# A memset behind each scatter on GpSimd, and the first weight loads ahead of the first row loads, in a gated cross-attention and mixture-of-experts kernel

## The chip, the cores and the metric

One core of a Trainium2 chip. The metric is the device time of one execution in microseconds, lower is better; the median of the runs counts. Five engines run side by side: TensorE (PE, matrix products), VectorE (DVE), ScalarE (ACT), GpSimd (POOL) and SyncE (SP, which here only issues DMAs). Each engine takes its own instructions in order and they meet at semaphores.

## The reference, cut to what matters

```python
x = x + tanh(g_xattn) * cross_attention(layernorm(x), ctx)        # 32 x 128 tokens of 128, 16 heads, 120 keys
t = layernorm(x)                                                  # 4096 tokens
scores = t @ gate_w + gate_b                                      # 8 experts
top_vals, top_idx = top_k(scores, 2)
p = softmax(top_vals)
h = relu(t @ w1[e] + b1[e])                                       # 128 -> 512
y = h @ w2[e] + b2[e]                                             # 512 -> 128
x = x + tanh(g_ffn) * sum over the token's two experts of p * y
```

Each token needs only its two experts. The kernel sorts token rows by expert in HBM and computes full tiles of 256 rows of one expert.

## The kernel before

The 32 batches are 8 groups of 4. Attention goes in rounds, one batch a round (`round_(k)`, k = 0 to 31), and the rounds 32 to 37 that follow finish the last groups. All engines have their own `round_(k)`, and the order of their work is written out by hand from one plan (`PLAN`, `entries_of`). Two rounds or so behind its attention, each group goes through layernorm, gate and routing on DVE; `posu` then holds the row of each token and choice in the HBM buffer `zs`, which is sorted by expert.

On POOL, `scatter(F, part, parts)` writes the rows of group F into `zs` by indirect DMAs, eight for each group, two for each part. `scatter_out(b, i)` writes 128 result rows `yo` of the experts into the HBM buffer `res`, by indices `dpos`. Both kinds stand in POOL's program in a fixed order: in each of the rounds 32 to 37 first the scatters into `zs` that are due (group 6 in rounds 33 to 36, two a round; group 7, all eight, in round 37), in round 34 also the layernorm of group 7, then two (round 32) or four scatters of result rows.

The experts' tiles come in two blocks: block 0 has the 16 tiles that are surely full after 6 groups, block 1 has 23 tiles with the rest. When a block's groups are counted, DVE writes its table `tab`: for each tile its expert and its first row in `zs`. Of each tile PE does two half steps (`first_product`, L748: hidden layer of half the columns) and two `y_step` (L770: second product of 128 rows, L776: transposes of rows to come). 48 half steps of block 0 are in the rounds 32 to 37, and the rest of block 0 and then block 1 follow behind the rounds.

SP loads each tile's weights (`load_w`, L538: 578 KB into one of NW = 4 buffers `wbuf`) and rows (`load_z`, L551: 132 KB into one of NZ = 6 buffers `zin`). `load_w(n)` waits for tile n - 4 to be done; `load_z` of a block's first tile waits for the table and for all scatters of the block's groups into `zs`. Its loop goes over the tiles in order, and lets rows lead by six tiles and weights by four, in turn; the bound `known` holds it to the present block until the rounds of the plan are used up, which is the case from tile i = 12 of block 0:

```python
while z_next < min(N0[b] + i + NZ, known) or w_next < min(N0[b] + i + NW, known):
    if z_next < min(N0[b] + i + NZ, known):
        load_z(z_next)
        z_next += 1
    if w_next < min(N0[b] + i + NW, known):
        load_w(w_next)
        w_next += 1
```

DVE's `yo` has ten tiles of buffers; DVE waits with a tile's result until the scatters of ten tiles earlier have landed. At the end SP waits for all scatters into `res`, loads both results of each token, DVE and ACT weigh and add them, and the output is stored.

Of the kernel before, what the change touches and what calls it, by code (L numbers as in the profile page):

```python
# [13 lines left out]
B, LQ, D = 32, 128, 128  # L14
# [4 lines left out]
GB = 4  # L19
# [24 lines left out]
NB = len(SB)  # L44
# [3 lines left out]
TH = TS // 128  # L48
# [11 lines left out]
NW = 4  # L60
# [5 lines left out]
NTAB = 13  # L66
# [19 lines left out]
SUBS = [2 * TH * (n + 1) for n in NTB]  # L86
# [39 lines left out]
def rows_out(i):  # L126

    return i - TH if i >= TH else None
# [33 lines left out]
def tile_of(n):  # L162

    b = max(b for b in range(NB) if N0[b] <= n)
    return b, n - N0[b]
# [63 lines left out]
def at(group, per_group, k):  # L229

    return group * per_group + k


def wait(eng, sem, value):

    if value > 0:
        eng.wait_ge(sem, value)


def build(nc, x, ctx, mask, g_x, g_f, wq, bq, wk, bk, wv, bv, wo, bo, gate_w, gate_b, w1, b1, w2, b2,  # L240
          ident, sel, iota, hmask, out):
    with ExitStack() as es:
        def sb(name, shape, dt=F32):
            return es.enter_context(nc.sbuf_tensor(name, shape, dt))

        def ps(name):
            return es.enter_context(nc.psum_tensor(name, [128, 512], F32))

        def sem(name):
            return es.enter_context(nc.semaphore(name))  # L250
# [118 lines left out]
        yg = sb("yg", [128, NYG, UB, 2, D])  # L369

        spare = sb("spare", [128, 1])

        Sb = [ps(f"S{g}") for g in range(NHG)]
        Tb = ps("T")
# [45 lines left out]
        table_step = sem("table_step")  # L420
# [11 lines left out]
        dsum_done = sem("dsum_done")  # L432
        y_out = [sem(f"y_out{r}") for r in range(NYO)]
        yg_in = [sem(f"yg_in{r}") for r in range(NYG)]
        comb_first = sem("comb_first")
        weighed = sem("weighed")
        comb_done = sem("comb_done")
# [26 lines left out]
        def ready(eng, *key):  # L464

            eng.wait_ge(e_ready, ENTRY[key] + 1)
# [33 lines left out]
        def _(sp):  # L500
# [32 lines left out]
            def load_w(n):  # L533

                b, i = tile_of(n)
                wait(sp, yo_done, TH * (n - NW + 1))
                e = sp.value_load(tab[0:1, b, 1, i:i + 1], min_val=0, max_val=NE - 1)
                sp.dma_start(wbuf[:, n % NW, :], wpk[bass.ds(e, 1)].squeeze(0)).then_inc(w_in[n % NW], 16)  # L538

            def load_z(n):  # L540

                b, i = tile_of(n)
                if i == 0:
                    sp.wait_ge(table_step, NTAB * (b + 1))
                    for q in range(2):
                        sp.wait_ge(scat[q], 16 * 2 * GB * ((LAST[b] + 1 - q) // 2))
                if n >= NZ:
                    c, j = tile_of(n - NZ)
                    sp.wait_ge(zt_done, ZT_THROUGH[STEP_OF_ROWS[c, TH * j + TH - 1]])
                row = sp.value_load(tab[0:1, b, 0, i:i + 1], min_val=0, max_val=ROWS - TS)  # L550
                sp.dma_start(zin[:, n % NZ, :, :], zs[bass.ds(row, TS)].rearrange("(h p) d -> p h d", p=128)  # L551
                             ).then_inc(z_in[n % NZ], 16)
# [13 lines left out]

            sp.wait_ge(wpk_done, N_WPK)
            w_next = z_next = 0
            for b in range(NB):
                for i in range(NTB[b]):  # L570
                    known = N0[b + 1]
                    if b + 1 < NB and ROUND_OF.get((b, 2 * TH * (i + 1) - 1), NEVER) > GB * (LAST[b + 1] + 1) + 1:
                        known = N0[b + 2]
# [7 lines that stand above are left out]
# [360 lines left out]
        def _(pool):  # L941
            def rstd(mv, r, done, G):

                nc.gpsimd.tensor_tensor(r[:, 0, :], mv[:, :, 1], eps4[:], ALU.add).then_inc(done, 1)
                pool.wait_ge(done, at(G, 2, 1))
                nc.gpsimd.tensor_tensor(r[:, 1, :], r[:, 0, :], mhalf4[:], ALU.pow).then_inc(done, 1)  # L946

            def normalise(dst, G, mv, r, done, r_done):
                pool.wait_ge(r_done, at(G, 2, 2))
                for i in range(GB):  # L950
                    ins = nc.gpsimd.tensor_scalar(dst[:, i, :], batch_x(G, i), mv[:, i, 0:1], r[:, 1, i:i + 1],  # L951
                                                  ALU.subtract, ALU.mult)
                ins.then_inc(done, 1)

            def masked_keys(G):

                freed(pool, "K", G)
                if G >= 2:
                    pool.wait_ge(s_ready, NP * (G - 1))
                for j in range(HG):  # L960
                    ins = nc.gpsimd.tensor_scalar(Kb[:, G % 2, j, :], Kt[:], hm[:, j:j + 1], None, ALU.mult)  # L961
                ins.then_inc(kb_done, 1)

            def residual_base(G):

                if G >= 1:
                    freed(pool, "PROJ", G - 1)
                nc.gpsimd.tensor_tensor(xb[:], group_x(G), bo_sb[:].unsqueeze(1).broadcast_to((128, GB, D)),
                                        ALU.add).then_inc(xb_done, 1)

            def behind_sums(k):

                if 1 <= k <= B:
                    pool.wait_ge(pv_done, k)

            def scatter(F, part, parts):

                if part == 0:
                    if F == 0:
                        pool.wait_ge(zs_clear, 16)  # L980
                    pool.wait_ge(z2_done, F + 1)
                    pool.wait_ge(route_step, at(F, ROUTE, R_POS))
                for i in range(GB):
                    for k in range(2):
                        if (2 * i + k) * parts // (2 * GB) != part:
                            continue
                        nc.gpsimd.indirect_dma_start(  # L987
                            out=zs, out_offset=bass.IndirectOffsetOnAxis(ap=posu[:, F, k, i:i + 1], axis=0),
                            in_=z2[:, F % 2, i, :], in_offset=None).then_inc(scat[F % 2], 16)

            def scatter_out(b, i):

                q = rows_out(i)
                if q is None:
                    return
                n, h = N0[b] + q // TH, q % TH
                pool.wait_ge(yo_done, TH * N0[b] + q + 1)
                nc.gpsimd.indirect_dma_start(  # L998
                    out=res, out_offset=bass.IndirectOffsetOnAxis(ap=dpos[:, n % NDP, h:h + 1], axis=0),
                    in_=yo[:, n % NYO, h, :], in_offset=None).then_inc(y_out[n % NYO], 16)  # L1000

            def round_(k):
                G, p = divmod(k, GB)
                F, parts = SCATTERS[p]
                if p == 2 and 0 <= G - 1 < NG:
                    pool.wait_ge(ln2_step, at(G - 1, 2, 2))
                    rstd(mv2, rstd2, rstd2_done, G - 1)
                    if G >= 3:
                        pool.wait_ge(scat[(G - 1) % 2], 16 * 2 * GB * ((G - 1) // 2))
                    normalise(z2[:, (G - 1) % 2, :, 0:D], G - 1, mv2, rstd2, z2_done, rstd2_done)  # L1010
                if 0 <= G + F < NG and G + F + 1 not in LAST:
                    for part in parts:
                        behind_sums(k)
                        scatter(G + F, part, GB)
                if G - 1 in LAST:
                    for part in LAST_SCATTERS[p] if G < NG else range(GB) if p == 1 else ():
                        behind_sums(k)
                        scatter(G - 2, part, GB)
                if p == 2 and G + 1 < NG:
                    masked_keys(G + 1)  # L1020
                if p == 3 and G + 2 < NG:
                    pool.wait_ge(ln1_step, at(G + 2, 2, 2))
                    rstd(mv1, rstd1, rstd1_done, G + 2)
                    ready(pool, "Z", G + 1)
                    normalise(z1, G + 2, mv1, rstd1, z1_done, rstd1_done)
                if p == 3 and G < NG:
                    residual_base(G)
                for b, j in PLAN.get(k, []):
                    if j % 2:
                        scatter_out(b, j // 2)  # L1030

            nc.gpsimd.memset(eps4[:], EPS)
            nc.gpsimd.memset(mhalf4[:], -0.5)
# [26 lines left out]
            for b in range(NB):  # L1060
                for j in range(PLANNED[b], SUBS[b]):
                    if j % 2:
                        scatter_out(b, j // 2)

        @block.vector
        def _(dve):
# [382 lines left out]
```

## Time and profile before

| | |
|---|---|
| median of 3 runs | 470.88 us (470.21 to 473.05) |
| profiled execution | 470.7 us, its span 468.9 us, mean granted clock 0.952 |
| PE busy | 407.8 us (87%) |
| POOL busy | 271.9 us (58%) |
| DVE, ACT busy | 292.8 us (62%), 268.5 us (57%) |
| scatters into `zs` (L987) | 64, mean 993 ns |
| scatters into `res` (L998) | 78, mean 958 ns |
| weight loads into `wbuf` | 39 of 578.0 KB |
| row loads into `zin` | 39 of 132.0 KB, median 3.3 us to landing |

Times in rows are microseconds from the start of the span unless marked ns. A DMA's row on POOL is the time that the engine works on it, and a row on SP the time in its queue; the data land later. Granted clock 1.00 is TensorE at 2.4 GHz, 0.50 at 1.2 GHz; a stretch with both lies between. Attention ends at about 278 us, the expert stage runs from there to 444 us, and the weighing of results takes the rest.

### The profile page before, as it was taken

The page shows a single profiled execution, that of the slowest core. Times are in us where ns is not written, and L with a number is a line of the kernel's source. Part 1 is how long each engine was busy: PE and PEld are TensorE (multiplying, and loading weights), DVE is VectorE, ACT ScalarE, POOL GpSimd, SP SyncE. Part 2 cuts the span into 40 slices and gives each one's busy share as a digit, 9 for nine tenths or more (in the row PEclk, how much of TensorE's full clock was granted, in tenths as well). Part 3 has the DMA queues.
Part 4 walks back from the last instruction along what each step waited for, and adds up shares of the span by engine and source line. Part 5 has one row for each costly group of instructions (what it writes and reads, how often), then busy time and mean ns, then how long its engine had stood idle before and what let it go on. Part 6 is the DMA issues. An engine that isn't in the chain of part 4 may idle for free.

```text
span 468.9 us, 12339 instructions
## 1 busy us (share of the span) xinstructions
PE 407.8 (87%) x4299; PEld 328.3 (70%) x4299; DVE 292.8 (62%) x1042; ACT 268.5 (57%) x816; POOL 271.9 (58%) x297
## 2 busy tenths in 40 slices
PE   1799999998999999999998768999979999999800
PEld 1467777767676767677676556999868999999700
DVE  1758788887988978978878852535512333333257
ACT  1378787877686777777774622344423444444344
POOL 8855048089498497695881630687775545545600
PEclk9999999999999999999999865999989999999965
DMA  3999999920000000000000045577667677776278
GB/s 84 233 297 413 412 408 320 157 74 14 19 19 19 21 13 25 14 26 13 27 21 12 23 122 180 178 231 227 207 177 252 193 235 232 231 222 203 91 251 291
DMA packets 48153, 72.54 MB, mean 155 GB/s; under 512 B 8053, under 2 KB 32637, under 8 KB 48093
## 3 DMA queue, kind: packets, MB, share of 16 engines
q1 hardware_dynamic: 43549, 62.32, 43.6%
q0 software_dynamic: 4544, 9.45, 5.7%
q8 instruction: 35, 0.57, 0.5%
q14 instruction: 25, 0.20, 0.1%
HBM read 41.83 MB, written 34.66 MB: 163 GB/s over the span
## 4 chain that ended last, share of the span: by engine, by line
PE 50%; POOL 19%; DVE 11%; issue 7%; ACT 5%; DMA 5%; SPq 2%; POOLq 0%; ACTq 0%; DVEq 0%
PE U L748 7%; PE S L770 7%; POOL zs L987 6%; PE O L770 6%; POOL Kb L961 6%; PE T L748 6%; ACT P L842 4%; PE S L636 4%; POOL z L951 4%; PE S L646 3%; PE O L676 3%; PE U L654 3%; PE O L686 2%; DVE orec L1119 2%; PE E L628 2%
## 5 line engine op out<-in xcount | busy, mean ns | idle before, releaser
L842 ACT ACTIVATE P<-S,nmax 128x120 f32<-128x120 f32 x512 | 135.8, 412 | 56.8 <-DVE nmax L1098 56.8
L998 POOL DMA_INDIRECT res<-yo,dpos x78 | 74.7, 958 | 72.0 <-DVE yo L1268 62.6
L987 POOL DMA_INDIRECT zs<-z,posu x64 | 63.5, 993 | 66.1 <-DVE posu L1184 47.1
L1098 DVE TENSOR_REDUCE nmax<-S 128x4 f32<-128x480 f32 x128 | 75.0, 649 | 14.9 <-PE S L646 9.3
L636 PE MATMUL S<-mb_r,I_r 128*128 128x480 f32 x128 | 61.4, 484 | 7.9 <-ACT P L842 6.1
L879 ACT ACTIVATE H<-U,wbuf 128x256 f32<-128x256 f32 x82 | 34.4, 470 | 52.7 <-PE U L748 52.6
L879 ACT ACTIVATE H<-T,wbuf 128x256 f32<-128x256 f32 x74 | 31.0, 470 | 48.7 <-PE T L748 48.7
L951 POOL TENSOR_SCALAR z<-X,mv,rstd 128x128 f32<-128x128 f32 x64 | 50.1, 789 | 2.7 <-POOL rstd L946 2.4
L961 POOL TENSOR_SCALAR Kb<-Kt,hm 128x480 f32<-128x480 f32 x32 | 47.1, 1485 | 6.6 <-ACT Kt L863 6.3
L748 PE MATMUL U<-zT,wbuf 128*128 128x256 f32 x164 | 45.4, 402 | 1.6 <-ACT H L879 1.6
L770 PEld LDWEIGHTS S<-wbuf,H 128*128 128x128 f32 x312 | 42.5, 199 | 2.9 <-issue 0.8
L748 PE MATMUL T<-zT,wbuf 128*128 128x256 f32 x148 | 39.4, 389 | 4.8 <-DMA wbuf<-wpk 3.5
L770 PE MATMUL S<-wbuf,H 128*128 128x128 f32 x312 | 43.1, 283 | 0.3
L770 PEld LDWEIGHTS O<-wbuf,H 128*128 128x128 f32 x312 | 40.8, 192 | 1.9
L636 PEld LDWEIGHTS S<-mb_r,I_r 128*128 128x128 f32 x128 | 24.4, 191 | 25.1 <-ACT P L842 19.4
L654 PE MATMUL T<-I,P 128*120 128x128 f32 x260 | 40.4, 279 | 1.3 <-ACT PT L849 0.8
L770 PE MATMUL O<-wbuf,H 128*128 128x128 f32 x312 | 41.1, 275 | 0.0
L646 PE MATMUL S<-Kb,Q 32*128 32x480 f32 x256 | 34.8, 612 | 4.9 <-POOL Kb L961 4.8
L654 PE MATMUL U<-I,P 128*120 128x128 f32 x252 | 38.4, 276 | 0.4 <-ACT P L842 0.4
L1251 DVE SCALAR_TENSOR_TENSOR dsum<-zin,exf 128x2 f32<-128x2 f32 x39 | 8.6, 221 | 45.9 <-PE O L776 45.9
L654 PEld LDWEIGHTS T<-I,P 128*120 128x120 f32 x260 | 32.5, 140 | 6.3 <-ACT P L842 2.0
L676 PE MATMUL O<-PT,Vm 120*32 120x128 f32 x1024 | 35.4, 280 | 0.7 <-issue 0.7
(166 smaller groups left out, 689.5 us busy)
## 6 DMA issues: line engine op xcount, KB each, us to landing
wbuf<-wpk SPq DMA_DIRECT2D x39, 578.0 KB
zs<-zero SPq DMA_DIRECT2D x1, 17952.0 KB, 61.8
zin<-zs SPq DMA_DIRECT2D x39, 132.0 KB, 3.3
yg<-res SPq DMA_DIRECT2D x16, 256.0 KB, 3.9
wpk<-in_w SPq DMA_DIRECT2D x1, 2048.0 KB, 58.2
wpk<-in_w SPq DMA_DIRECT2D x8, 256.0 KB, 8.8
out<-X SPq DMA_DIRECT2D x16, 128.0 KB, 3.5
ctx_sb<-in_ctx SPq DMA_DIRECT2D x1, 1440.0 KB, 18.2
```

Of the source, the lines that this page charges most:

```text
L636: mm(Sb[n % NHG][:, 0:HG * LK].rearrange("p (j k) -> p j k", j=HG), I_r[:], mb_r[:].unsqueeze(1).broadcast_to((128, HG, LK)), start=True, ...
L654: last = nc.tensor.transpose(t_bank(n)[0:LK, j * LQ:(j + 1) * LQ], P[:, n % 4, j, :], I[:])
L676: mm(Ob[32 * j:32 * j + 32, 0:LQ], Vm[:, G % 2, i * HG + j, 32 * g:32 * g + 32], PT[:, (NHG * k + g) % NPT, j * LQ:(j + 1) * LQ], start=(g ...
L748: last = mm(u_bank(a)[:, c * TS:(c + 1) * TS], wbuf[:, n % NW, h * 128:(h + 1) * 128], zT[:, n % 2, :], start=True, stop=True)
L770: last = mm(y[:, 2 * 128:3 * 128], H[:, n % 2, c, h * 128:(h + 1) * 128], wbuf[:, n % NW, FF + c * D:FF + (c + 1) * D], start=(c == 0), st ...
L842: ins = nc.scalar.activation(P[:, n % 4, j, :], a[:, j * LK:(j + 1) * LK], ACT.Exp, bias=nmax[:, n % 4, j:j + 1])
L879: nc.scalar.activation(H[:, n % 2, h, :], u_bank(a)[:, c * TS:(c + 1) * TS], ACT.Relu, bias=wbuf[:, n % NW, W_B1 + h:W_B1 + h + 1]).then_i ...
L951: ins = nc.gpsimd.tensor_scalar(dst[:, i, :], batch_x(G, i), mv[:, i, 0:1], r[:, 1, i:i + 1], ALU.subtract, ALU.mult)
L961: ins = nc.gpsimd.tensor_scalar(Kb[:, G % 2, j, :], Kt[:], hm[:, j:j + 1], None, ALU.mult)
L987: nc.gpsimd.indirect_dma_start(out=zs, out_offset=bass.IndirectOffsetOnAxis(ap=posu[:, F, k, i:i + 1], axis=0), in_=z2[:, F % 2, i, :], in ...
L998: nc.gpsimd.indirect_dma_start(out=res, out_offset=bass.IndirectOffsetOnAxis(ap=dpos[:, n % NDP, h:h + 1], axis=0), in_=yo[:, n % NYO, h, ...
L1098: v.tensor_reduce(nmax[:, n % 4, :], Sb[n % NHG][:, 0:HG * LK].rearrange("p (j k) -> p j k", j=HG), AX_X, ALU.max, negate=True).then_inc(m ...
```

## The change

Two edits.

In the expert stage (rounds from 32 on, and after them) each scatter on POOL is followed by `pause()`: a memset of `idle`, 370 f32 in each of 128 partitions, that first waits for the memset before it. The last eight scatters of result rows have none.

On SP, `load_w(0)` to `load_w(3)` are issued ahead of the loop, and `load_w` of a block's first tile waits for the block's table itself. The loop is as before.

```diff
--- before.py
+++ after.py
@@ -369,6 +369,7 @@
         yg = sb("yg", [128, NYG, UB, 2, D])
 
         spare = sb("spare", [128, 1])
+        idle = sb("idle", [128, 370])
 
         Sb = [ps(f"S{g}") for g in range(NHG)]
         Tb = ps("T")
@@ -432,6 +433,7 @@
         dsum_done = sem("dsum_done")
         y_out = [sem(f"y_out{r}") for r in range(NYO)]
         yg_in = [sem(f"yg_in{r}") for r in range(NYG)]
+        paused = sem("paused")
         comb_first = sem("comb_first")
         weighed = sem("weighed")
         comb_done = sem("comb_done")
@@ -533,6 +535,8 @@
             def load_w(n):
 
                 b, i = tile_of(n)
+                if i == 0:
+                    sp.wait_ge(table_step, NTAB * (b + 1))
                 wait(sp, yo_done, TH * (n - NW + 1))
                 e = sp.value_load(tab[0:1, b, 1, i:i + 1], min_val=0, max_val=NE - 1)
                 sp.dma_start(wbuf[:, n % NW, :], wpk[bass.ds(e, 1)].squeeze(0)).then_inc(w_in[n % NW], 16)
@@ -566,6 +570,9 @@
 
             sp.wait_ge(wpk_done, N_WPK)
             w_next = z_next = 0
+            while w_next < NW:
+                load_w(w_next)
+                w_next += 1
             for b in range(NB):
                 for i in range(NTB[b]):
                     known = N0[b + 1]
@@ -968,12 +975,20 @@
                 nc.gpsimd.tensor_tensor(xb[:], group_x(G), bo_sb[:].unsqueeze(1).broadcast_to((128, GB, D)),
                                         ALU.add).then_inc(xb_done, 1)
 
+            spaces = [0]
+
+            def pause():
+
+                wait(pool, paused, spaces[0])
+                nc.gpsimd.memset(idle[:], 0.0).then_inc(paused, 1)
+                spaces[0] += 1
+
             def behind_sums(k):
 
                 if 1 <= k <= B:
                     pool.wait_ge(pv_done, k)
 
-            def scatter(F, part, parts):
+            def scatter(F, part, parts, spaced=False):
 
                 if part == 0:
                     if F == 0:
@@ -987,8 +1002,10 @@
                         nc.gpsimd.indirect_dma_start(
                             out=zs, out_offset=bass.IndirectOffsetOnAxis(ap=posu[:, F, k, i:i + 1], axis=0),
                             in_=z2[:, F % 2, i, :], in_offset=None).then_inc(scat[F % 2], 16)
-
-            def scatter_out(b, i):
+                        if spaced:
+                            pause()
+
+            def scatter_out(b, i, spaced):
 
                 q = rows_out(i)
                 if q is None:
@@ -998,6 +1015,8 @@
                 nc.gpsimd.indirect_dma_start(
                     out=res, out_offset=bass.IndirectOffsetOnAxis(ap=dpos[:, n % NDP, h:h + 1], axis=0),
                     in_=yo[:, n % NYO, h, :], in_offset=None).then_inc(y_out[n % NYO], 16)
+                if spaced:
+                    pause()
 
             def round_(k):
                 G, p = divmod(k, GB)
@@ -1011,11 +1030,11 @@
                 if 0 <= G + F < NG and G + F + 1 not in LAST:
                     for part in parts:
                         behind_sums(k)
-                        scatter(G + F, part, GB)
+                        scatter(G + F, part, GB, k >= B)
                 if G - 1 in LAST:
                     for part in LAST_SCATTERS[p] if G < NG else range(GB) if p == 1 else ():
                         behind_sums(k)
-                        scatter(G - 2, part, GB)
+                        scatter(G - 2, part, GB, k >= B)
                 if p == 2 and G + 1 < NG:
                     masked_keys(G + 1)
                 if p == 3 and G + 2 < NG:
@@ -1027,7 +1046,7 @@
                     residual_base(G)
                 for b, j in PLAN.get(k, []):
                     if j % 2:
-                        scatter_out(b, j // 2)
+                        scatter_out(b, j // 2, True)
 
             nc.gpsimd.memset(eps4[:], EPS)
             nc.gpsimd.memset(mhalf4[:], -0.5)
@@ -1060,7 +1079,7 @@
             for b in range(NB):
                 for j in range(PLANNED[b], SUBS[b]):
                     if j % 2:
-                        scatter_out(b, j // 2)
+                        scatter_out(b, j // 2, b + 1 < NB or j < SUBS[b] - 8 * TH)
 
         @block.vector
         def _(dve):
```

## Rows read from the trace of the kernel before

**Rows 1.** Busy time of each engine in three stretches; columns are engines, granted clock, DMA share, GB/s.

```profile
282.00:288.00 6.00, 4.38 (x11) 2.76 (x10) 1.84 (x11) 1.68 (x4) 0.00 (x0) 0.50 0.94 283
...
348.70:352.20 3.50, 3.41 (x13) 3.07 (x14) 0.00 (x0) 0.84 (x2) 2.71 (x3) 0.55 0.93 242
...
380.00:440.00 60.00, 60.00 (x420) 56.70 (x419) 18.55 (x94) 27.19 (x65) 31.15 (x33) 1.00 0.68 212
```

**Rows 2.** The chain that ended last, at the seam: start, duration, what.

```profile
340.05 2.34 DMA zs<-z,posu
...
343.24 0.39 SPq L551
...
344.40 4.35 DMA wbuf<-wpk
```

**Rows 3.** Timeline of PE, first work after the seam: start, duration, idle before.

```profile
348.79 1.85 PE L748 MATMUL T<-zT,wbuf 128*128 128x256 f32 x4 [3.48 <-DMA wbuf<-wpk]
```

**Rows 4.** Timeline of SP, weight and row loads: start and time in the queue.

```profile
276.34 0.39 SPq L538 DMA_DIRECT2D wbuf<-wpk  x1
...
277.49 0.38 SPq L551 DMA_DIRECT2D zin<-zs  x1
...
330.75 5.81 SPq L538 DMA_DIRECT2D wbuf<-wpk  x2
```

**Rows 5.** Groups of instructions on POOL by shape: busy us, mean ns.

```profile
L1041 POOL MEMSET oneV<- 120x128 f32 x1 | 0.2, 197 | 0.0
```

**Rows 6.** Timeline of POOL at the start of the program.

```profile
1.39 0.97 POOL L1038 MEMSET zero<- 128x1056 f32 x1
...
2.31 0.10 POOL L1039 MEMSET CU<- 128x8 f32 x1
```

**Rows 7.** Timeline of POOL, round of group 2, rounds 32 on, second block.

```profile
110.05 1.03 POOL L987 DMA_INDIRECT zs<-z,posu  x1 [0.17 <-issue]
...
293.91 0.96 POOL L998 DMA_INDIRECT res<-yo,dpos  x1 [0.93 <-DVE yo L1268]
...
295.38 0.96 POOL L987 DMA_INDIRECT zs<-z,posu  x1 [0.52 <-issue]
...
302.48 0.95 POOL L998 DMA_INDIRECT res<-yo,dpos  x1 [0.97 <-DVE yo L1268]
...
303.50 0.19 POOL L944 TENSOR_TENSOR rstd<-mv,eps 128x4 f32<-128x4 f32 x1
...
308.34 1.09 POOL L987 DMA_INDIRECT zs<-z,posu  x1 [0.18 <-issue]
...
311.00 0.96 POOL L998 DMA_INDIRECT res<-yo,dpos  x1 [0.30 <-issue]
...
322.38 0.95 POOL L998 DMA_INDIRECT res<-yo,dpos  x1 [0.30 <-DVE yo L1268]
...
362.70 0.96 POOL L998 DMA_INDIRECT res<-yo,dpos  x1 [4.02 <-DVE yo L1268]
...
403.75 0.96 POOL L998 DMA_INDIRECT res<-yo,dpos  x1 [0.85 <-DVE yo L1268]
...
405.67 0.96 POOL L998 DMA_INDIRECT res<-yo,dpos  x1 [0.97 <-DVE yo L1268]
```

**Rows 8.** The chain that ended last, at the start of the expert stage.

```profile
277.49 3.21 DMA zin<-zs
...
280.84 0.45 PE O L776
```

**Rows 9.** Landing times: scatters into zs (indices posu), row loads into zin.

```profile
DMA to landing us min/median/max: 2.3/2.4/3.9
...
DMA to landing us min/median/max: 2.4/3.3/4.8
```

**Rows 10.** Instructions on tile tab: the last write of each block's table.

```profile
L1230 DVE TENSOR_SCALAR tab<-rowt x2: 175/176/178, 265.5 to 334.6; 128x16 int32<-128x16 f32 x1, 128x23 int32<-128x23 f32 x1
```

## Prediction

> **What bounds the kernel now.** I read the busy time by stretches first, to see which engine has no room in the stage that the change touches. In [rows 1] TensorE (PE, second column) is busy 60.00 of 60 us between 380 and 440 us at a granted clock of 1.00, and GpSimd (POOL) only about half: there the experts' matrix products set the pace. I then read the chain that ended last, to see what PE waited for there. In [rows 2] it goes from the last scatter of routed rows into `zs` (starts on GpSimd at 340.05, lands 2.34 us later) through SyncE's (SP's) load of rows at 343.24 to a weight load at 344.40, which takes 4.35 us. PE takes up its work at 348.79, after 3.48 us without any [rows 3]. The SP queue in [rows 4] says why a weight load stands behind a scatter: after two weight loads from 330.75, in 5.81 us, SP issues nothing until that row load. In the code, SP's loop lets the row loads lead by six tiles and the weight loads by four. At i = 12 of the first block the bound `known` opens the second block, `load_z(16)` comes first, waits for every scatter into `zs`, and `load_w(15)`, the last weights of the first block, is queued behind it. PE takes its products in a fixed order, so it stops at tile 15 until group 7's last scatter has landed. That scatter stands at the end of a queue on GpSimd which, by [rows 7], has run with no slack since 303.50. So at the seam of the two blocks the bound is GpSimd's queue, though GpSimd is idle half the time later.
>
> **Part one: the pauses.** After each spaced scatter GpSimd runs one memset of 370 f32 in each partition and, before the next memset, waits for the one before, which is long done. The trace has no such memset, so I interpolate [rows 5, 6]: 128 elements took 0.20 us, 1056 took 0.97 us, so (0.97 - 0.20) / 928 = 0.83 ns an element, and 370 take 0.20 + 242 x 0.00083 = 0.40 us. The rows also bear on how such spans are to be read. From the start of the 1056-element memset (1.39) to that of the next instruction (2.31) are 0.92 us, not 0.97. The Trainium skill (Perfetto Trace Analysis, GPSIMD Engine Instruction) advises to time this engine by start-to-start spacing and not by the reported spans. By that the memset would be about 0.35 us and the whole sum below some 1.3 us less; I keep the spans, since the spacing of the instructions around it goes in on its own here.
>
> What one pause adds is not the memset alone, because two neighbouring scatters have idle time between them already. In [rows 7] ten scatters without a wait start at 311.00 to 322.38: 11.38 / 9 = 1.264 us each, 0.96 busy and 0.30 idle. With a memset between, the rows around other GpSimd work apply: an operation starts 0.07 us after a scatter ends (302.48 + 0.95 to 303.50), and a scatter after an operation comes 0.17 to 0.18 us after its end and takes 1.03 us (110.05, after the masked keys) or 1.09 us (308.34, after the normalisation). End to end: 0.06 + 0.40 + 0.17 + 1.03 = 1.66 us, which is +0.40 a pause; with 0.18 and 1.09 it is 1.73, +0.47; with a plain 0.96 us scatter 1.60, +0.34. I take the middle row, +0.40, and keep 0.34 and 0.47. Less than nothing is excluded: the engine runs in order, no row shows an operation starting inside a scatter, and a memset gives nobody anything.
>
> Now the count, on the path to the last `zs` scatter. In rounds 32 and 33 GpSimd still waits for rows of PE. Row 1 starts at 293.91 either way; group 6's first scatter moves from 295.38 to 293.91 + 1.66 = 295.57, and five steps of 1.66 bring the last scatter of round 33 to 303.87 instead of 302.48. With its pause, 0.45, the statistics of round 34 start at 305.34 instead of 303.50: 1.84 us late. From 308.34 to 340.05 nothing in the trace waits: rounds 34 to 36 have 2 + 4 scatters each and round 37 begins with the 8 of group 7, so 26 scatters, 25 pauses between them, 25 x 0.40 = 10.0 us. The last scatter is **11.8 us late** (the low price gives 1.48 + 8.5 = 10.0, the high one 2.26 + 11.75 = 14.0). Everything behind it is late by the same: SP's row load 16, `load_w(15)` behind it, and PE, which ran out of work at 348.79 - 3.48 = 345.3 and has nothing else in its order. After the seam PE, SP, ScalarE and VectorE repeat the schedule of before. GpSimd's backlog of ten rows grows by 10 x 0.40 = 4 us, and the trace of before has 4.02 us of idle there, ahead of the first row of the second block (362.70). In the second block a row comes each 1.81 or 1.93 us (403.75 and 405.67: 0.85 or 0.97 idle, 0.96 busy); 1.66 fits into their mean of 1.87, so the 38 pauses there cost nothing, and if that cover were gone they would cost 38 times what is over. The last eight rows have none, so the tail keeps its times.
>
> **Part two: weights before rows.** Loads 0 to 3 wait for the table only. [Rows 10] have its last write to `tab` at 265.5, so SP can issue the four from about 266.8 to 270.3, where it sat before in the wait for group 5's scatters. Row load 0 keeps its place behind these scatters; row load 1 loses the weight load in front of it and goes from 277.49 to 276.34 [rows 4]. In [rows 8] PE waited for that load until 280.84 and then began the first product, so this is worth 1.15 us. The four loads are 2312 KB; at the 283 GB/s of 282 to 288 us [rows 1] they need 8.2 us, so they end at about 276, hardly ahead of row load 0. That is the doubt. [Rows 9]: a scatter lands in 2.3 to 3.9 us, median 2.4, a row load in 2.4 to 4.8, and in [rows 8] load 1 took 3.21 with a weight load just ahead. At best row load 1 lands 0.8 us quicker, 1.95 us in all. At worst the scatter lands 1.5 us later and the row load takes 1.6 more, and the start is 1.95 us late. The Trainium skill (DMA: Bandwidth & Descriptors, Issuing engines are not separate DMA queues) says that transfers of SP and of GpSimd run on the same 16 DMA engines and interleave, which speaks against this move: by it the four loads slow down the very scatters that row load 0 waits for. With that full 1.5 us the gain would turn into a loss of 0.35. I take 1.15, since a weight load stood just ahead of row load 1 before too. The order of SP's queue changes nowhere else: from i = 1 on rows lead by six and weights by four as before, and `load_w(15)` stays behind `load_z(16)`. The early gain also brings GpSimd's queue forward by 1.15, so it counts in full.
>
> **Clock.** [Rows 1] grant 0.50 at 282 to 288 and 0.55 in 348.7 to 352.2, that is the lower of the two levels, 1.2 GHz, after PE had stood still or waited. PE will now idle some 15 us at the seam instead of 3.5. It starts at the lower level in either case; I add nothing, and keep up to +2 us for a longer slow start (0.55 over 3.5 us is 3.15 us at the lower level, which lost 1.6; I allow a little more than as much again). Were the start of the stage to keep the higher level because the gap there is shorter, the 4.38 us that PE is busy in 282 to 288 would be 2.2, and with the slow time on either side I put the end at -3 us. I take nothing of it.
>
> **Sum.** 468.9 + 11.8 - 1.15 = 479.55 us of span; the profiled execution had 1.8 us around its span, 481.35; it stood 0.18 under the median of the runs, which makes **481.5 us**, 10.6 over 470.88.
>
> **Rivals.** (a) Faster: the memset disappears in the 0.30 us that lie between scatters anyway, and only the weights' gain is left: 470.9 - 1.15 = 469.7, down to 466 with the clock. It decides below 1.15 / 25 = 0.05 us a pause. For it: this idle time has no releaser but "issue". Against it: after other work a scatter still needs 0.17 and a longer 1.03. (b) Half hidden: the memset runs into the 0.30 us and costs 0.10 to 0.20 a pause; 0.6 + 2.5 to 0.9 + 5.0, less 1.15: 473 to 475.6, no change that can be told at the low end. (c) Worse than said: memsets become long beside VectorE and DMA, 0.7 us each. Then a step is 1.96, over the 1.87 of PE's rows, GpSimd never catches up, and the second block runs at its pace: 25 x 0.70 + 3.5 = 21 at the seam and 38 x 0.09 = 3.4 after, 494. Against it: nine steps from 311.00 to 322.38 ran beside VectorE, PE and the loads and none of them grew. (d) The edit does not keep weight load 15 behind the scatters, and PE can do the last two tiles' four steps of 1.87 us meanwhile, 7.5 less: about 474. Against it: there are four weight buffers, and load 15 needs tile 11's.
>
> **Chances.** Forecast 0.80, (a) 0.05, (b) 0.07, (c) 0.06, (d) 0.02. The forecast alone reaches from 478.9 (10.0 late, 1.95 early) to 486.9 (14.0 late, 1.95 lost at the start), and the clock's ends add 3 below and 2 above. Both doubtful parts are hardly at their ends together, so I take 476 to 487, which leaves out (a), (b), (c), (d) and a little of the forecast. A change under 1% (4.7 us) is no change by this measurement, whose three runs differ by 0.6%. Faster by over 1%: 0.04; within 1%: 0.08; slower by over 1%: 0.88.
>
> **What would show it.** Right: memsets of about 0.40 us on GpSimd; scatters of rounds 34 to 37 at 1.66 instead of 1.26 us; the last `zs` scatter near 350.7; PE without work from about 344 to 359.5 with a wait for `wbuf`; the second block unchanged after that; four weight loads before 271 and row load 1 near 276.3. Wrong: steps under 1.4 us, a seam where PE never waits for load 15, or a start of the stage that comes later than 281.

## The result, and the profile after

The changed kernel takes 482.34 us (median of 10 runs, 480.72 to 485.97), the kernel before, run beside it, 470.95: the ratio is 1.0235, 95% interval 1.0208 to 1.0262, so 9.8 to 12.3 us more. Forecast were 10.6 more and 481.5. The profiled execution has a span of 479.5 us. The sum came out right; two of its terms did not, and they leaned opposite ways.

The seam first, as in [rows 2, 3]. The chain that ended last, in the changed kernel:

```profile
350.10 2.67 DMA zs<-z,posu
353.63 0.39 SPq L555
354.79 4.48 DMA wbuf<-wpk
359.31 2.08 PE T L755 x4
```

And PE's timeline there, with the idle time before the products:

```profile
346.50 1.05 PE L777 MATMUL O<-wbuf,H 128*128 128x128 f32 x8
359.31 2.08 PE L755 MATMUL T<-zT,wbuf 128*128 128x256 f32 x4 [11.75 <-DMA wbuf<-wpk]
```

The shape is that of before, link for link: last scatter, row load 16, weight load 15, products. Only the scatter is later, 350.10 instead of 340.05, and PE's wait has grown from 3.48 to 11.75 us. Nothing new bounds the kernel: the old bound is hit harder.

GpSimd's timeline (start, duration, idle before) shows why the scatter is later:

```profile
305.86 0.43 POOL L983 MEMSET idle<- 128x370 f32 x1
306.23 0.22 POOL L951 TENSOR_TENSOR rstd<-mv,eps 128x4 f32<-128x4 f32 x1
...
315.85 0.96 POOL L1015 DMA_INDIRECT res<-yo,dpos  x1 [0.16 <-issue]
316.81 0.42 POOL L983 MEMSET idle<- 128x370 f32 x1
317.39 0.97 POOL L1015 DMA_INDIRECT res<-yo,dpos  x1 [0.16 <-issue]
...
350.10 0.96 POOL L1002 DMA_INDIRECT zs<-z,posu  x1 [0.16 <-issue]
...
373.78 0.96 POOL L1015 DMA_INDIRECT res<-yo,dpos  x1 [0.59 <-DVE yo L1287]
375.71 0.96 POOL L1015 DMA_INDIRECT res<-yo,dpos  x1 [0.54 <-DVE yo L1287]
```

The memset begins the moment the scatter ends, takes 0.42, and the next scatter starts 0.16 us later and takes its usual 0.96: a step is 317.39 - 315.85 = 1.54, and 1.55 on the mean of the last seven before 350.10, where [rows 7] had 1.264. In the second block the pause lies in idle time, as forecast: at 375.71 there is still 0.54 us of waiting for a row, where before there was 0.97.

The start of the stage, to be held against [rows 4, 8, 9]. SP's timeline:

```profile
266.56 3.74 SPq L542 DMA_DIRECT2D wbuf<-wpk  x4
278.94 7.75 SPq L555 DMA_DIRECT2D zin<-zs  x7
```

The chain there:

```profile
272.33 5.80 DMA zs<-z,posu
...
280.11 2.31 DMA zin<-zs
282.56 0.45 PE O L783
```

And, from the instructions on `posu`, how long the scatters into `zs` took to land (min, median, max):

```profile
DMA to landing us min/median/max: 2.3/2.6/6.5
```

The four weight loads go out at 266.56 as foreseen. But the last scatter of group 5, issued after them, takes 5.80 us to land instead of 2.31, and row load 0 leaves at 278.94 instead of 275.13. Row load 1 then follows it directly and lands in 2.31 instead of 3.21. The scatter starts among the traffic of the four loads. Up to 276 us the DMA engines are nearly always busy, as they were not before; they are at 0.15 in the microsecond behind that, and the scatter lands at 278.13. The busy times of 270 to 276 us, before and changed, with the DMA share second from the end, are

```profile
270.00:276.00 6.00, 4.51 (x48) 3.75 (x51) 3.94 (x20) 2.80 (x9) 3.34 (x4) 0.55 0.11 37
```

```profile
270.00:276.00 6.00, 3.68 (x77) 2.99 (x77) 5.12 (x21) 2.46 (x8) 3.97 (x4) 1.00 0.94 324
```

### The profile page after: what moved, and what is told of

Read it like the earlier page. It is cut to its first block, busy times and chain, and to the rows that moved or that the text cites. A ratio compares the mean times of both kernels' runs of the same rounds, so it can differ in the third digit from the quotient of the medians.

```text
span 479.5 us, 12426 instructions
## 1 busy us (share of the span) xinstructions
PE 406.7 (85%) x4299; PEld 326.8 (68%) x4299; DVE 295.2 (62%) x1042; ACT 268.3 (56%) x816; POOL 308.6 (64%) x383
## 4 chain that ended last, share of the span: by engine, by line
PE 47%; POOL 22%; DVE 12%; issue 7%; ACT 5%; DMA 5%; SPq 2%; POOLq 0%; ACTq 0%; DVEq 0%
PE U L755 7%; POOL zs L1002 7%; PE S L777 6%; POOL Kb L968 6%; PE T L755 6%; PE O L777 6%; ACT P L849 4%; POOL z L958 4%; PE S L643 4%; PE S L653 3%; PE O L683 3%; PE U L661 2%; PE O L693 2%; DVE orec L1138 2%; PE E L635 2%
## 5 line engine op out<-in xcount | busy, mean ns | idle before, releaser
L755 PE MATMUL T<-zT,wbuf 128*128 128x256 f32 x148 | 39.6, 391 | 13.1 <-DMA wbuf<-wpk 11.8
L755 PEld LDWEIGHTS T<-zT,wbuf 128*128 128x128 f32 x148 | 25.7, 194 | 16.0 <-DMA wbuf<-wpk 11.9
L983 POOL MEMSET idle<- 128x370 f32 x86 | 36.3, 423 | 0.1
```

What stands on the lines that cost most here:

```text
L755: last = mm(u_bank(a)[:, c * TS:(c + 1) * TS], wbuf[:, n % NW, h * 128:(h + 1) * 128], zT[:, n % 2, :], start=True, stop=True)
```

## The experiments

**Which half costs (1).** The pauses alone: the change without the early weight loads.

```diff
-            while w_next < NW:
-                load_w(w_next)
-                w_next += 1
```

> The pauses as in the change, the weight loads in their old places. Theory: the pauses alone cost more than the whole change seems to lose at the seam less what the start lost. In the trace of the changed kernel a step of scatter and memset is 1.55 us instead of 1.264, so 25 steps give 7.15 us, and the rounds 32 and 33 some 1.0 us: the last scatter into zs about 8.2 us later than before, 479.1 us. Rival, the prediction as it stood: a pause is worth 0.40 and the early weights are a gain of 1.15, so without them this kernel is slower than the changed one, 483.5 us.

482.67 us against 472.29 of the kernel before on the same chip, ratio 1.0228 (1.0206 to 1.0250): 9.7 to 11.8 us. Within the noise, the pauses alone are the whole loss. The figure decides nothing between the two expectations: with this chip's 472.29 as the base the theory gives 480.4 and the rival 484.8, both outside the interval, and the time lies midway. The rows and the next run say more. Its timelines of GpSimd and of PE (the `rstd` row begins the layernorm of group 7, called the statistics of round 34):

```profile
306.13 0.21 POOL L946 TENSOR_TENSOR rstd<-mv,eps 128x4 f32<-128x4 f32 x1
...
349.99 0.96 POOL L997 DMA_INDIRECT zs<-z,posu  x1 [0.16 <-issue]
```

```profile
358.88 2.08 PE L750 MATMUL T<-zT,wbuf 128*128 128x256 f32 x4 [11.43 <-DMA wbuf<-wpk]
```

From the statistics to the last `zs` scatter are 43.86 us here, 43.87 in the changed kernel: the pauses act alike with and without the early loads, and a step has the theory's length. The theory's total is still some 2 us short; this comes up again at the end.

**Which half costs (2).** The weight loads alone: the same three lines put into the kernel before, with `load_w`'s wait for the table.

> The first four weight loads ahead of the first row loads, no pauses. Theory: the loads hold up the scatters of group 5 (5.80 us to landing in the changed kernel's chain, 2.31 before), row load 0 is issued some 3.8 us later, the first product starts 1.7 us later, and as GpSimd's queue hangs on that start all of it is carried to the end: +1.6, 472.6 us. Rival, the prediction: -1.15, 469.8 us. A second rival: the start's loss is made good at the seam, 471.0 us.

473.04 against 472.29, ratio 1.0013 (0.9998 to 1.0029): between 0.1 us less and 1.4 us more. The gain of 1.15 that the prediction counted on is outside that interval. The chain shows what ate it. Before, and in this run:

```profile
271.72 2.31 DMA zs<-z,posu
...
275.13 0.44 SPq L551
```

```profile
274.34 5.17 DMA zs<-z,posu
...
280.32 0.40 SPq L553
...
281.49 2.33 DMA zin<-zs
...
283.96 0.45 PE O L781
```

The scatter takes 5.17 - 2.31 = 2.86 us longer to land. Row load 0 follows the landing 0.3 us sooner, row load 1 follows row load 0 1.2 us sooner, and it lands 3.21 - 2.33 = 0.88 quicker. From the scatter's start to the first work of the stage on PE are 283.96 - 274.34 = 9.62 us, against 280.84 - 271.72 = 9.12 before ([rows 8]): 0.5 us are left, as a loss. The seam does not make it good: from the first result scatter (295.21 here, 291.99 before) to the last `zs` scatter are 48.00 us, 48.06 before. But a loss of this size can't be told from chance: from the last scatter of group 5 to the first result scatter are 20.87 us here, and 20.27 to 21.13 in the four traces of this case whose order up to there is that of before. What is shown is that nothing was gained. The first theory (+1.6) was too high; the total of the second rival (no change) lies inside the interval. The two halves add up: 1.0228 and 1.0013 make 1.0241 against 1.0235 for both.

**Pauses behind the seam.** The change with pauses up to round 37 only.

```diff
-                        scatter_out(b, j // 2, b + 1 < NB or j < SUBS[b] - 8 * TH)
+                        scatter_out(b, j // 2, False)
```

> The change, but with pauses in the rounds 32 to 37 alone: none behind the last ten scatters of the first block and the 38 of the second. Theory: only pauses ahead of the last scatter into zs cost, so this is the changed kernel's time, 482.3 us, within 1 us. Rival: GpSimd's backlog behind the seam costs too, 48 x 0.286 = 13.7 us of work at most, of which a few would show: 478 to 480 us.

482.91 us, ratio to before 1.0227 (1.0184 to 1.0269), beside 1.0235 with all of them. The 48 pauses taken away cost nothing that shows, within an interval of 2 us either way. The cost lies with the 38 that are left; 33 of these stand ahead of the last `zs` scatter.

**The size of the pause, smaller.** A memset of 8 elements.

```diff
-                nc.gpsimd.memset(idle[:], 0.0).then_inc(paused, 1)
+                nc.gpsimd.memset(idle[:, 0:8], 0.0).then_inc(paused, 1)
```

> The change with a memset of 8 elements instead of 370, about 0.10 us. Theory: a scatter behind a memset starts 0.16 us after it instead of 0.30 behind another scatter, so a step is 0.96 + 0.10 + 0.16 = 1.22 us, a little less than 1.264 without any pause; 25 x -0.04 = -1.0, and the weights' loss of 1.6 stays: about 471.6 us. Rival: the 0.30 between scatters has to pass in any case, and a pause of whatever size costs at least its memset: 1.36 us a step, +2.4 + 1.6, 475 us.

473.40 against 472.29, ratio 1.0031 (1.0005 to 1.0056), little different from the weight loads alone. GpSimd's timeline:

```profile
298.50 0.96 POOL L1015 DMA_INDIRECT res<-yo,dpos  x1 [0.19 <-issue]
299.46 0.12 POOL L983 MEMSET idle<- 128x8 f32 x1
299.76 0.96 POOL L1015 DMA_INDIRECT res<-yo,dpos  x1 [0.19 <-issue]
```

0.96 + 0.12 + 0.19 = 1.27, the step of two scatters without any memset. Both guesses were wrong, in opposite directions: with this memset the step is no shorter than 1.26, and by the memsets of 0.42 us (step 1.55) and 0.73 us (next run) it gets longer only by what a memset exceeds some 0.13 us.

**The size of the pause, larger.** 740 elements (`idle` and its memset).

```diff
-        idle = sb("idle", [128, 370])
+        idle = sb("idle", [128, 740])
```

> The change with 740 elements in each memset instead of 370. Theory: a step is scatter, memset and a gap, 0.96 + 0.73 + 0.16 = 1.85 us, 0.59 over the 1.264 of before; 25 steps and the 3.2 of rounds 32 and 33 put the last scatter into zs 18 us behind the kernel before, and all of it shows, while in the second block 1.85 just fits into the 1.87 of a row: 489 to 491 us. Rival: GpSimd falls behind the rows of the second block or blocks the buffers of yo, and the cost grows faster than the steps: 494 us or more.

494.25 against 471.87, ratio 1.0472 (1.0440 to 1.0505): 22.4 us, about twice the cost of 370 elements and over what the theory gave. Rows of GpSimd, the first three on its way, the last its last scatter:

```profile
452.40 0.96 POOL L1015 DMA_INDIRECT res<-yo,dpos  x1 [0.17 <-DVE yo L1287]
...
457.08 0.73 POOL L983 MEMSET idle<- 128x740 f32 x1
...
459.84 0.96 POOL L1015 DMA_INDIRECT res<-yo,dpos  x1 [0.17 <-issue]
...
468.69 0.96 POOL L1015 DMA_INDIRECT res<-yo,dpos  x1 [0.30 <-issue]
```

From 452.40 to 459.84 four steps take 7.44 us, 1.86 each. That is as forecast, but it is the 1.87 of a row: GpSimd hardly wins back a backlog. PE's products ended at 464.7 in this trace and the last scatter landed at 468.69 + 2.23 = 470.9, 6.2 us later; before it was 443.9 and 447.1, 3.2 us. So 3 us of the overshoot come from what rival (c) of the prediction describes, GpSimd setting the pace of the second block; it begins to show with steps of 1.86. Rounds 32 and 33 give another 1.4 us: they grew by 4.6 us (table below), where the theory had 3.2.

**The kernel before, once more.**

> The kernel before once more, for the spread of single profiles: the first product of the stage was at 281.08 and the first row's scatter at 291.99 us in the first profile. If the pauses' runs begin 1.4 us later by chance, this one may too; if not, the pauses act on the start.

A single run, 473.66 us. GpSimd's timeline and PE's:

```profile
306.02 0.19 POOL L944 TENSOR_TENSOR rstd<-mv,eps 128x4 f32<-128x4 f32 x1
...
342.57 0.96 POOL L987 DMA_INDIRECT zs<-z,posu  x1 [0.30 <-issue]
```

```profile
351.36 1.75 PE L748 MATMUL T<-zT,wbuf 128*128 128x256 f32 x4 [3.52 <-DMA wbuf<-wpk]
```

The same program reaches the statistics of round 34 at 306.02 instead of 303.50, so the later start in the pauses' profiles is no more than one program shows between two profiles. From there up to PE's products the two traces of before agree to a few hundredths, and behind them to 0.4 us. So I measure by stretches within one trace (us):

| | first result scatter to statistics of round 34 | from there to last `zs` scatter | from there to PE's products | from there to the end of the span |
|---|---|---|---|---|
| before | 11.51 | 36.55 | 8.74 | 120.1 |
| before, once more | 11.66 | 36.55 | 8.79 | 120.5 |
| changed | 12.70 | 43.87 | 9.21 | 120.2 |
| pauses alone | 12.71 | 43.86 | 8.89 | 120.8 |
| 740 elements | 16.11 | 51.43 | 8.56 | 123.2 |

**Does the order on SP make the pauses cost?** The change, with weight loads 15 and 16 ahead of row load 16:

```diff
+                    while known > N0[1] and z_next == N0[1] and w_next <= N0[1]:
+                        load_w(w_next)
+                        w_next += 1
                     while z_next < min(N0[b] + i + NZ, known) or w_next < min(N0[b] + i + NW, known):
```

> The change, with weight loads 15 and 16 ahead of row load 16 in SP's queue. Theory: the pauses cost because PE's last tile of the first block waits for weights that stand behind the scatters; with them loaded PE works through its 7.5 us there and stops only at the rows of tile 16, whose load is issued at 353.6: first product of tile 16 near 358.5 instead of 368.6, about 472 us. Rival: the scatters hold up PE wherever it stands and the queue order is worth only what SP's two issues take, 480 us.

474.51 against 471.87, ratio 1.0051 (1.0031 to 1.0070). With the pauses all in place, three lines in SP's loop take back some 8.7 of the 11 us (from 1.0235 to 1.0051). PE's timeline, and two pieces of the chain that ended last:

```profile
355.04 0.41 PE L786 MATMUL S<-I,zin 128*128 128x128 f32 x2 [2.68 <-DMA zin<-zs]
356.13 0.44 PE L786 MATMUL O<-I,zin 128*128 128x128 f32 x1 [0.67 <-DMA zin<-zs]
...
361.42 1.13 PE L758 MATMUL T<-zT,wbuf 128*128 128x256 f32 x4 [1.40 <-DMA wbuf<-wpk]
```

```profile
349.27 2.52 DMA zs<-z,posu
...
352.65 0.39 SPq L555
```

PE no longer waits at tile 15; it finishes the first block and waits 2.68 us for the rows of tile 16, whose load (352.65) still stands behind the last scatter. Then come 0.67 for more rows and 1.40 for the weights queued behind them.

**The same in the kernel before**, without pauses:

> The kernel before, with weight loads 15 and 16 ahead of row load 16, no pauses. Theory: the 3.48 us of waiting at the seam go, PE goes on to 352.8 and takes the rows of tile 16, which landed at 346: first product of tile 16 near 354 instead of 357.5, -3.5, 467.5 to 468.5 us. Rival: the two weight loads take the DMA engines' time from the scatters of group 7 and row load 16 comes later by as much: 471 us.

467.71 against 471.87, ratio 0.9905 (0.9875 to 0.9936). PE does not wait for any load at the seam; ahead of tile 16 it has only a short gap, as before (0.40 at 357.49 there):

```profile
353.58 1.10 PE L753 MATMUL T<-zT,wbuf 128*128 128x256 f32 x4 [0.39 <-issue]
```

This run also says how the one before is to be read. The same lines gain 471.87 - 467.71 = 4.2 us where there are no pauses, so not all of the 8.7 is loss by the pauses taken back. Between the two kernels with the new order, 474.51 and 467.71, the change still costs 6.8 us, against 11 with the old order. So the order on SP accounts for some 4 us of the cost, and the rest stays. The sizes fit one reading: with the new order PE can spend the wait on the work that it still has in the first block, by the prediction some 7.5 us. That covers the 3.48 us of before whole. Of the 11.75 us of the changed kernel it leaves 4.25, and the trace above has 2.68 + 0.67 + 1.40 = 4.75 us of waiting for loads.

**How many weight loads go ahead.** One or two ahead, then row loads 0 and 1, then the old loop; the seam as before. The edit with one:

```diff
+            load_w(0)
+            load_z(0)
+            load_z(1)
+            w_next, z_next = 1, 2
```

> The kernel before with only the start changed: weight load 0, then row loads 0 and 1, then the old order; the seam as it was. Theory: the start alone gains what it gave on top of the new seam, some 3.5 us: row load 1 comes earlier, PE's gap is short and the clock stays at its higher level; as GpSimd's queue hangs on the start all of it arrives at the end, 467.5 to 468.5 us. Rival: the seam waits for group 7's scatters, which do not move, 471 us.

> As the one before with two weight loads ahead of the rows. Theory of the scatters held up by weight traffic: two loads end after the first of the last four scatters, the last lands in 3 to 4 us, the start gains less than with one load, 468.5 to 470 us, between one load and four. Rival: it is the place of row load 1 alone that counts and two loads are as good as one.

One: 468.48 against 472.02, ratio 0.9909 (0.9871 to 0.9948). Two: 468.93, 0.9913 (0.9879 to 0.9947). The intervals do not tell one from two, which suits the rival of the second run; a difference of 1 or 2 us would be hidden. SP's timelines have the first three row loads leave from 275.80 and from 275.74:

```profile
266.89 0.39 SPq L540 DMA_DIRECT2D wbuf<-wpk  x1
275.80 2.70 SPq L553 DMA_DIRECT2D zin<-zs  x3
```

```profile
267.49 1.54 SPq L540 DMA_DIRECT2D wbuf<-wpk  x2
275.74 2.69 SPq L553 DMA_DIRECT2D zin<-zs  x3
```

The last scatters started at 272.68 and 272.15. In the changed kernel, where weight loads also go first, 0.8 us lay between the landing (272.33 + 5.80) and row load 0 at 278.94; by that, as an estimate, they landed here about 2.3 and 2.8 us after their start. Four loads hold the scatters up, two hardly.

The rows are no longer what the stage's first products wait for. In the trace with one load they wait for the transposed rows that DVE copies behind the last work of attention:

```profile
279.97 2.04 PE L754 MATMUL U<-zT,wbuf 128*128 128x256 f32 x4 [0.15 <-DVE zT L1264]
```

The first result scatter comes 17.94 us (one load) and 19.02 us (two) after the last scatter of group 5, against 20.27 before and 20.28 in its second profile: 2.3 and 1.3 us. The runs gain some 4. Both traces are of the slowest of five executions, with a mean granted clock of 0.951 and 0.952, where the other four have 0.955 to 0.962 and the nine of before 0.951 to 0.955. So the rest of the gain may be time at the higher clock, as the theory of the first run had it; no trace of these two kernels shows it.

**Both repairs.** One weight load ahead and the new order at the seam, no pauses:

> As the one before, and at the start of the stage one weight load instead of four ahead of the rows, then row loads 0 and 1. Theory: one load of 578 KB is over before the last four scatters of group 5, they land in some 2.4 us as before, and row load 1 is issued 1.15 us earlier with no weight load ahead: 1.2 to 1.9 us off the kernel before it, 466 us. Rival: the start hangs on the scatters and the last rounds of attention and moves by less than 0.5 us.

464.22 against 471.87, ratio 0.9854 (0.9820 to 0.9888), the fastest of all. The repairs add: 0.9905 x 0.9909 = 0.9815, a little better than measured and outside its interval by 0.0005, so the sum is nearly whole. Against the new order at the seam alone (467.71) it is 3.5 us less, where the theory had 1.2 to 1.9. In this profile, the fastest of its four executions, PE had the higher clock at the start of the stage, where [rows 1] granted 0.50; the busy times of 284 to 290 us, with the granted clock third from the end, and one of the first products, which before took 2.04 us, are

```profile
284.00:290.00 6.00, 5.07 (x33) 4.29 (x32) 2.27 (x14) 2.61 (x7) 0.98 (x1) 1.00 0.92 264
```

```profile
283.38 1.10 PE L757 MATMUL U<-zT,wbuf 128*128 128x256 f32 x4 [0.91 <-ACT H L888]
```

## Why the prediction was right

**The bound: right.** The seam and GpSimd's queue ahead of it are confirmed by two edits: taking away 48 of the 53 pauses behind the last `zs` scatter changes nothing that shows, and a memset of 8 elements, which leaves the step at 1.26, takes nearly all of the loss away. The link by `load_w(15)` is confirmed by the new order on SP: with weight loads 15 and 16 ahead of `load_z(16)` the time falls from 482.34 to 474.51, near the 474 that rival (d) had for a kernel without this link. But the order is not the whole reason why the pauses cost: against the kernel with the new order and no pauses 6.8 of the 11 us are left, because PE then stands at the rows of tile 16, which hang on the same scatter.

**The count of pauses that cost: right.** 25 between the statistics of round 34 and the last scatter, those of rounds 32 and 33, and none behind that shows.

**The price of a pause: too high.** The prediction took +0.40 and held 0.34 for the least. The stretch from the statistics to the last scatter grew by 43.87 - 36.55 = 7.32, that is 0.29 a pause, not 10.0 us; rounds 32 and 33 gave 12.70 - 11.51 = 1.2, not 1.84. The memset itself was sized well (0.42 for 0.40). What failed is the step "the rows around other GpSimd work apply": scatters behind a normalisation took 1.09, behind the masked keys 1.03, but behind a memset 0.96, and the memset starts with the scatter's end and not 0.07 later. Rival (b) had a point: about 0.13 us of a memset lie in the gap, though the price is above its 0.10 to 0.20.

**The weight loads: no gain.** -1.15 was forecast, -0.1 to +1.4 measured. The doubt was named and under-sized: the last scatter was given 1.5 us of delay at worst, and in the six traces with four early loads it landed in 4.95 to 5.80 us, 2.6 to 3.5 more than before. Two of the prediction's own signs say so: row load 1 was issued at 280.11 and not near 276.3, and the stage began at 282.56, later than the 281 that it had named as a sign of being wrong. The second sign alone decides nothing, since the kernel before began at 283.20 in its second profile.

**What stays open.** The stretches of the table sum to 1.2 + 7.3 and up to 0.9 behind the scatter, about 9 us for the pauses; the runs give 9.7 to 11.8. The remaining 1 to 2 us are no longer than the distance between the starts of two profiles of one program (2.5 us at the statistics), and single profiles cannot place them. A hint, and no more: of the changed kernel's executions those with a mean granted clock of 0.946 or 0.947, the profiled one among them, took 480.7 to 482.3 us, and those with 0.937 to 0.942 took 482.1 to 486.0, so part of it may be time at the lower clock in executions that no trace shows. These 1 to 2 us made up, with the weights, for the pause's lower price; that the total fell so near the forecast is partly luck.

**The clock: as taken at the seam.** After 11.75 us without work PE restarted at the lower level (first line below, busy times of two stretches, granted clock third from the end) and came back to the higher one, as in [rows 1]. The two stretches behind the last scatter in the table grew together by 0.1 to 0.9 us in the two traces with pauses of 370 elements.

```profile
359.00:363.00 4.00, 3.69 (x13) 3.33 (x14) 0.00 (x0) 0.84 (x2) 3.51 (x6) 0.50 0.93 241
...
395.00:455.00 60.00, 59.83 (x419) 56.28 (x417) 18.25 (x92) 26.16 (x63) 42.84 (x61) 1.00 0.64 200
```

## What to carry to other kernels

When one queue interleaves loads of two kinds, look for the place where a load that only needs a free buffer stands behind one that waits for another engine; here three lines at that place gave 4 us, and with them the change cost 6.8 us instead of 11. An engine that is half idle over the run may be the bound for one stretch: price work that is added to it by the steps of that stretch, and count only those ahead of the last thing that somebody waits for. Before a load is moved forward, look at what is under way at that time and waited for: here four early loads added 2.6 to 3.5 us to the landing of the scatter that the stage's start hangs on.

## What was not expected

A gap of 0.30 us between two indirect scatters on GpSimd is partly usable: a memset of 0.12 us fits in it (step 1.27 against 1.264), one of 0.42 adds 0.29 and one of 0.73 adds 0.59. And four loads of 578 KB in flight more than doubled the landing time of the last 128-row scatter issued after them, from 2.31 to between 4.95 and 5.80 us, while with two such loads, issued from 267.49, it was about 2.8 by the estimate above.
